# Four graph layers on eight cores: a second input tile, vectors loaded later by broadcast, one signal per graph, and a new order of all steps

## The chip, the cores and the metric

The kernel runs on the 8 cores of one Trainium2 chip. Each core has its own engines: TensorE (PE, matrix products), VectorE (DVE), ScalarE (ACT), GpSimd (POOL) and SyncE (SP), which only issues transfers. The 128 graphs are split evenly, 16 to a core, and no core talks to another. The metric is the device time of the slowest core in microseconds (us).

## The reference

Each graph has 128 nodes with 256 features `x` and a 0/1 adjacency matrix `adj`. Four graph networks follow each other, each with a residual and a layer normalisation without weights:

```
x = layernorm(x + relu(heads(tanh(adj * (xc xp^T)) xp)))       # L0: 8 heads, xp = x Wp + bp, xc = xp C
x = layernorm(x + hyper(layernorm(relu(hyper(x) W1 + b1)) W2 + b2) + x)   # L1: hyper = D^-1 H B^-1 H^T
x = layernorm(x + relu(x Wk0 + T x Wk1 + T T x Wk2 + bk))      # L2: T = adj * exp(leaky_relu(si + sj)), rows scaled to sum 1
x = layernorm(x + relu(S xg Wl + bl + xg Wr))                  # L3: xg = x * sigmoid(deg Wd + bd), S = adj * (QK QK^T), scaled rows
```

All is float32. Where accuracy needs it, the kernel splits both factors of a product into a rounded part (`_hi`) and the rest (`_lo`), and computes hi·hi + hi·lo + lo·hi.

## The kernel before

A core works on its 16 graphs in 8 pairs, `p` = 0 to 7; a tile of a pair holds both graphs beside each other, index `g`. All four layers of a pair are cut into about 90 named steps. Each engine's program is one straight list of (step, pair), sorted by the numbers in the table `PLAN` (`timetable`): they set nothing but this order. An engine takes its list strictly in order and waits in it on semaphores; pairs 0 to 7 are interleaved, some at L0 while others are at L3. `BANK` gives every product of every pair one of the 8 PSUM banks; a product waits until the last user of its bank has been read.

Names used below:

- `xp`: x Wp of L0, from `xT0_hi`/`xT0_lo`, the split of the transposed input in `xt_in`. `xp_read` (VectorE) adds the bias `bp`, `xpT_turned` transposes it, `xcT` multiplies it by C, `scores0_0` and `scores0_1` make the head scores, `mask_0` to `mask_3` (VectorE, L1029) multiply by adj, `tanh_0`/`tanh_1` follow on ScalarE, and `headsT` (L1819) ends L0's products.
- `once_...` steps prepare weights, once. `once_w_1` loads W1, W2, gamma and beta; `once_w_2` and `once_w_3` those of L2 and L3. `once_beta_turned` (L1758) is beta W2, `once_w2_sum` (L1749) the column sum of gamma W2, `once_u` (L1689) two vectors of L2.
- Vectors: `once_v` loads 4 rows of 1,026 numbers into one partition each; one-row products (`once_bp`, `once_b1`, `once_b2k`, `once_v3a`, `once_v3b`, L1701 and L1725) spread them over the 128 partitions in PSUM, and ScalarE or VectorE copies them to SBUF.
- A layer's end: `res` (residual), `layer_stats` (bn_stats for each graph, L1011), `aggregate` (L1018), `var`, `rstd` on GpSimd, `shift`, and `x_next` = `normalise` on ScalarE (L691), which writes x1 to x4, one instruction for each graph. x1 goes to `pxT` (L1663), x2 to `xT2` (L1585).
- `warm_up` (L1901): products of ones into an unused bank, 128x512 each, placed by the table like any step. Nothing reads them.

Of the kernel before, what the change touches and what calls it, by code (L numbers as in the profile page):

```python
# [35 lines left out]
VROW = 4 * D + 2  # L36
# [55 lines left out]
    "xt_loaded": [120, 707, 2486, 3015, 3766, 4316, 4877, 5477],
    "adj_loaded": [168, 216, 600, 648, 2125, 2169, 2563, 2606],
    "once_ones_r": [184],
    "once_z3_ones": [189],
    "once_v": [264],
    "once_wp_hi": [412],
    "once_w_2": [456],
    "once_wp_lo": [485],
    "xT0_hi": [499, 2264, 2807, 3527, 4101, 4669, 5269, 6166],  # L100
    "once_w_1": [504],
    "edge_w": [544, 1128, 2432, 3474, 3888, 5010, 6002, 6144],
# [13 lines left out]
    "deg_inv_1": [1046, 1459, 4092, 4182, 5017, 5854, 6727, 7143],
    "node_r": [1077, 1479, 4111, 4202, 5036, 6009, 6773, 7162],
    "once_bp": [1301],
    "once_b1": [1310],
    "once_b2k": [1318],  # L120
    "once_bp_read": [1332],
    "once_b1_read": [1340],
    "once_v3a": [1351],
    "once_v3b": [1359],
    "once_v3a_read": [1381],
    "xp_read": [1400, 2839, 4544, 6462, 8598, 11306, 13862, 16064],
    "once_b2k_read": [1431],
    "xpT_turned": [1479, 2918, 4742, 6756, 8711, 11488, 13965, 16339],
# [1915 lines left out]
```

## Time and profile before

| | us |
|---|---|
| median of 3 runs | 279.98 (279.97 to 280.01) |
| the profiled execution | 280.24 |
| its span, core 2, the slowest | 278.4 |
| spans of the eight cores | 273.4 to 278.4 |
| TensorE busy, share of the span | 258.1, 93% |
| VectorE busy, share of the span | 235.1, 84% |
| ScalarE, GpSimd busy | 163.1, 98.0 |

The span runs from the first to the last instruction of one core; the time of an execution has a little more around it. TensorE's 258.1 us include the warm-up products.

### The profile page before, as it was taken

The page shows a single profiled execution, that of the slowest core. Times are in us where ns is not written, and L with a number is a line of the kernel's source. Part 1 is how long each engine was busy: PE and PEld are TensorE (multiplying, and loading weights), DVE is VectorE, ACT ScalarE, POOL GpSimd, SP SyncE. Part 2 cuts the span into 40 slices and gives each one's busy share as a digit, 9 for nine tenths or more (in the row PEclk, how much of TensorE's full clock was granted, in tenths as well). Part 3 has the DMA queues.
Part 4 walks back from the last instruction along what each step waited for, and adds up shares of the span by engine and source line. Part 5 has one row for each costly group of instructions (what it writes and reads, how often), then busy time and mean ns, then how long its engine had stood idle before and what let it go on. Part 6 is the DMA issues. An engine that isn't in the chain of part 4 may idle for free.

```text
span 278.4 us, 5695 instructions; the slowest of 8 cores (273.4 to 278.4 us)
## 1 busy us (share of the span) xinstructions
PE 258.1 (93%) x1988; PEld 223.3 (80%) x1988; DVE 235.1 (84%) x663; ACT 163.1 (59%) x332; POOL 98.0 (35%) x134
## 2 busy tenths in 40 slices
PE   7999998999998999999989999989998999999860
PEld 5878887898896889789967888978987989887750
DVE  2442799978997898999899999999979999989593
ACT  3145746665475675687558775577655665554631
POOL 3103244241624160154451504352264163451441
PEclk9965999999999999999999999999999999999995
DMA  6970221131010010001110100000100001001102
GB/s 164 269 266 4 75 75 41 40 77 40 1 41 0 2 38 2 0 4 39 40 38 0 41 0 12 28 4 0 41 0 0 2 0 38 4 2 38 40 0 75
DMA packets 7268, 11.00 MB, mean 40 GB/s; under 512 B 580, under 2 KB 5700, under 8 KB 6984
## 3 DMA queue, kind: packets, MB, share of 16 engines
q1 hardware_dynamic: 7240, 10.64, 12.3%
q8 instruction: 16, 0.26, 0.5%
q14 instruction: 12, 0.10, 0.1%
HBM read 8.54 MB, written 2.10 MB: 38 GB/s over the span
## 4 chain that ended last, share of the span: by engine, by line
PE 53%; DVE 27%; issue 9%; ACT 7%; POOL 3%; POOLq 0%; ACTq 0%; DVEq 0%
PE psum L1575 28%; PE psum L1901 6%; DVE stats L1011 3%; PE psum L1585 2%; DVE shift L1043 2%; POOL rstd L560 2%; PE psum L1791 2%; DVE wts L1230 2%; ACT wts L691 2%; DVE att L1029 1%; DVE res L1159 1%; PE psum L1819 1%; PE psum L1663 1%; PE psum L1965 1%; PE psum L1632 1%
## 5 line engine op out<-in xcount | busy, mean ns | idle before, releaser
L560 POOL TENSOR_TENSOR rstd<-var_eps,minus_half 128x2 f32<-128x2 f32 x32 | 23.6, 738 | 42.3 <-DVE var_eps L1037 41.7
L1901 PE MATMUL psum<-ones_r 128*128 128x512 f32 x70 | 23.4, 476 | 2.0 <-DVE ones_r L1445 2.0
L691 ACT ACTIVATE x<-res,shift,rstd 128x256 f32<-128x256 f32 x32 | 17.5, 598 | 10.8 <-DVE shift L1043 10.6
L1029 DVE TENSOR_TENSOR att<-psum,adjT 128x512 f32<-128x512 f32 x32 | 20.4, 679 | 4.0 <-PE psum L1640 4.0
L1575 PE MATMUL psum<-wk_hi,xT_hi 128*128 128x258 f32 (+1 forms) x64 | 23.0, 359 | 0.7 <-DVE res L1159 0.7
L1575 PE MATMUL psum<-wk_hi,xT_lo 128*128 128x258 f32 (+1 forms) x64 | 21.6, 338 | 0.0
L1575 PE MATMUL psum<-wk_lo,xT_hi 128*128 128x258 f32 (+1 forms) x64 | 21.6, 338 | 0.0
L1901 PEld LDWEIGHTS psum<-ones_r 128*128 128x128 f32 x70 | 15.0, 230 | 5.6 <-DVE ones_r L1445 2.0
L1575 PE MATMUL psum<-w_hi,zT_hi 128*128 128x256 f32 x64 | 18.9, 295 | 0.3 <-DVE zT_lo L1006 0.2
L691 ACT ACTIVATE wts<-wts,shift,rstd 128x256 f32<-128x256 f32 x24 | 13.0, 600 | 10.4 <-DVE shift L1043 10.4
L1575 PE MATMUL psum<-w_hi,zT_lo 128*128 128x256 f32 x64 | 18.0, 281 | 0.0
L1575 PE MATMUL psum<-w_lo,zT_hi 128*128 128x256 f32 x64 | 18.0, 281 | 0.0
L609 POOL TENSOR_TENSOR xT_lo<-xt_in,xT_hi 128x512 fp32r<-128x512 f32 x8 | 10.4, 1305 | 18.2 <-ACT xT_hi L686 18.2
L618 POOL TENSOR_TENSOR x_rest<-x,b_half 128x512 f32<-128x512 f32 x8 | 10.4, 1294 | 16.8 <-DVE res L1159 15.1
L1575 PE MATMUL psum<-w_hi,pxT_hi 128*128 128x512 f32 x32 | 13.3, 415 | 1.7 <-DVE pxT_lo L1006 0.9
L1575 PE MATMUL psum<-wlr_hi,xg_hi 128*128 128x512 f32 x32 | 14.0, 437 | 0.6 <-DVE wts L1059 0.6
L1575 PEld LDWEIGHTS psum<-wk_hi,xT_hi 128*128 128x128 f32 x64 | 12.1, 188 | 2.5 <-DVE res L1159 0.9
L642 POOL TENSOR_TENSOR wts<-wts,vec 128x512 f32<-128x512 f32 x8 | 10.7, 1336 | 8.5 <-ACT wts L950 8.5
L1575 PEld LDWEIGHTS psum<-wk_hi,xT_lo 128*128 128x128 f32 x64 | 12.0, 188 | 1.5
L573 POOL TENSOR_SCALAR early<-early 128x512 f32<-128x512 f32 x8 | 4.9, 618 | 23.0 <-ACT early L875 23.0
L1575 PEld LDWEIGHTS psum<-wk_lo,xT_hi 128*128 128x128 f32 x64 | 12.1, 189 | 1.0
L1059 DVE SCALAR_TENSOR_TENSOR wts<-psum,node_r,b_bc 128x512 f32<-128x512 f32 x16 | 11.9, 746 | 1.0 <-PE psum L1575 0.6
(209 smaller groups left out, 890.0 us busy)
## 6 DMA issues: line engine op xcount, KB each, us to landing
xt_in<-in_xt SPq DMA_DIRECT2D x8, 256.0 KB, 3.2
x<-in_x SPq DMA_DIRECT2D x8, 256.0 KB, 2.8
out<-wts SPq DMA_DIRECT2D x8, 256.0 KB, 2.1
wts<-in_w SPq DMA_DIRECT2D x1, 1028.0 KB, 11.9
wts<-in_w SPq DMA_DIRECT2D x1, 1027.0 KB, 7.9
adjT<-in_adj_t SPq DMA_DIRECT2D x8, 128.0 KB, 3.9
wts<-in_w SPq DMA_DIRECT2D x1, 769.0 KB, 12.0
wts<-in_w SPq DMA_DIRECT2D x1, 384.0 KB, 3.6
```

The lines of the kernel that those rows point to most:

```text
L560: pool.tensor_tensor(rstd[k][:, :], var_eps[k][:, :], minus_half[:, :], ALU.pow) \
L609: pool.tensor_tensor(xT0_lo[:, :, :, :], xt_in[:, :, :, :], value(xT0_hi[:, :, :, :]), ALU.subtract) \
L618: pool.tensor_tensor(x1_rest[:, :, :], xs[1][:, :, :], rows(b2_half), ALU.add) \
L642: pool.tensor_tensor(rz3[:, :, 0:D], rz3[:, :, 0:D], rows(bl_bc), ALU.add).then_inc(sem("r_bias"), 1)
L691: last = act.activation(dst[:, g, :], res[k][:, g, :], ACT.Identity, scale=rstd[k][:, g:g + 1], bias=shift[k][:, g:g + 1])
L1011: last = dve.bn_stats(stats[k][:, g, :], res[k][:, g, :])
L1029: dve.tensor_tensor(att[p % 2][:, q, :, :, :], ps(f"att_{q}", p).rearrange("p (g c n) -> p g c n", g=G, c=NC), adjT[p][:, :, :].unsqueeze( ...
L1043: dve.scalar_tensor_tensor(out=shift[k][:, :], in0=mean_var[k][:, :, 0], scalar=-1.0, in1=rstd[k][:, :], op0=ALU.mult, op1=ALU.mult) \
L1059: dve.scalar_tensor_tensor(out=hid[:, g, :], in0=ps(f"hid_{g}", p), scalar=node_r[:, p, g:g + 1], in1=b1_bc[:, :], op0=ALU.mult, op1=ALU.a ...
L1230: last = dve.scalar_tensor_tensor(out=gate_arg[:, g, :], in0=wd_bc[:, :], scalar=prop[p][:, G * (P + 1) + g:G * (P + 1) + g + 1], in1=bd_b ...
L1575: last = pe.matmul(dst, a, r, start=b == 0 and j == 0, stop=b == len(lhs) - 1 and j == 2)
L1901: pe.matmul(ps("warm_up", p), ones_r[:, :], ones_r[:, :].unsqueeze(1).to_broadcast([P, 4, P]), start=True, stop=True)
```

## The change

1. `xt_in`, `xT0_hi` and `xT0_lo` get a second buffer each. A load or a split of pair p now waits for pair p-2's use, not for pair p-1's.
2. Of the vectors, only bp, bk and ab are still spread by one-row products. b1 and b2 (`v1`) and bl, Wd and bd (`v3`) are loaded from DRAM straight into all 128 partitions, 768 numbers to each, by two broadcast transfers (384 KB written by each). Their products and copies go.
3. Gamma's scaling of W2 on ScalarE (4 instructions) goes; `w2_sum` multiplies raw W2 by a broadcast column of gamma, and `w2_f` is 4 instructions on VectorE, one for each chunk.
4. `normalise` signals after each graph (semaphores x1 to x4 count two for a pair), `bn_stats` and `res1` too. `pxT` and `xT2` walk graph by graph, each behind its own wait. All other readers wait for the second graph's signal.
5. All numbers of `PLAN` and `BANK` are new. Warm-ups: 40 instead of 70. The scratch space for descriptors is set to 1,024.

```diff
-    "once_u": [1651],
+    "once_u": [1781],
+PARTS = {"x1": 2, "x2": 2, "x3": 2, "x4": 2, "res1": 2,
+         "stats0": 2, "stats1": 2, "stats2": 2, "stats3": 2,
...
-        xt_in = sb("xt_in", [P, NC, G, P])
+        xt_in = [sb(f"xt_in{k}", [P, NC, G, P]) for k in range(2)]
...
+            def once_v_1_step(n, p):
+                sp.dma_start(vec1[:, :], v1.partition_broadcast(P)).then_inc(sem("v_1"), 16)
+            def once_v_3_step(n, p):
+                sp.dma_start(vec3[:, :], v3.partition_broadcast(P)).then_inc(sem("v_3"), 16)
...
-                wait(sp, "xT0_hi", p)
-                wait(sp, "xT0_lo", p)
+                wait(sp, "xT0_hi", p - 1)
+                wait(sp, "xT0_lo", p - 1)
+                wait(sp, f"xt{p % 2}_loaded", p // 2, 16)
...
             def normalise(k, n, dst):
                 wait(act, f"shift{k}", n)
                 for g in range(G):
-                    last = act.activation(dst[:, g, :], res[k][:, g, :], ACT.Identity,
-                                          scale=rstd[k][:, g:g + 1], bias=shift[k][:, g:g + 1])
-                last.then_inc(sem(f"x{k + 1}"), 1)
+                    act.activation(dst[:, g, :], res[k][:, g, :], ACT.Identity, scale=rstd[k][:, g:g + 1],
+                                   bias=shift[k][:, g:g + 1]).then_inc(sem(f"x{k + 1}"), 1)
...
-                act.mul(gamma_h[:, :], gamma_c[:, :], 0.5).then_inc(sem("gamma_h"), 1)
-                act.wait_ge(sem("gamma_h"), 1)
-                for k in range(NK):
-                    last = act.activation(w2_f[:, k, :], w2_raw[:, k, :], ACT.Copy, scale=gamma_h[:, k:k + 1])
-                last.then_inc(sem("w2_scaled"), 1)
+                act.mul(gamma_h[:, :], gamma_c[:, :], 0.5)
+                act.mul(gamma_m[:, :], gamma_c[:, :], -0.5 / HID).then_inc(sem("gamma_h"), 1)
...
             def layer_stats(k, n):
-                wait(dve, f"res{k}", n)
-                for g in range(G):
-                    last = dve.bn_stats(stats[k][:, g, :], res[k][:, g, :])
-                last.then_inc(sem(f"stats{k}"), 1)
+                for g in range(G):
+                    wait(dve, f"res1_{g}" if k == 1 else f"res{k}", n)
+                    dve.bn_stats(stats[k][:, g, :], res[k][:, g, :]).then_inc(sem(f"stats{k}"), 1)
...
-                dve.scalar_tensor_tensor(out=w2_f[:, :, :],
-                                         in0=ps("w2_sum", 0)[:, 0:D].unsqueeze(1).to_broadcast([P, NK, D]),
-                                         scalar=-1.0 / HID, in1=w2_f[:, :, :], op0=ALU.mult, op1=ALU.add) \
-                    .then_inc(sem("w2_f"), 1)
+                for k in range(NK):
+                    last = dve.scalar_tensor_tensor(out=w2_f[:, k, :], in0=w2_raw[:, k, :], scalar=gamma_h[:, k:k + 1],
+                                                    in1=ps("w2_sum", 0)[:, 0:D], op0=ALU.mult, op1=ALU.add)
+                last.then_inc(sem("w2_f"), 1)
...
             def pxT_step(n, p):
-                wait(pe, "x1", n)
-                wait(pe, "prop_read", n)
                 claim("pxT", n)
-                for c in range(NC):
-                    for g in range(G):
+                for g in range(G):
+                    wait(pe, f"x1_{g}", n)
+                    if g == 0:
+                        wait(pe, "prop_read", n)
+                    for c in range(NC):
...
+    nc = bacc.Bacc("TRN2", target_bir_lowering=False, num_devices=CORES,
+                   dynamic_dma_scratch_size=1024)
```

What the table moves is seen in the engines' lists. First place: TensorE at pair 0's L0. In the list of before, the vectors' one-row products (from `att`) and `once_u` (L1689 to L1694) stand ahead of pair 0's xcT (here the product of xpT_hi and c_hi), and the scores (L1640) ahead of beta and w2_sum:

```order
L1725 MATMUL psum<-att,ones 128x256 x3
L1701 MATMUL psum<-att,ones 128x512
L1701 MATMUL psum<-att,ones 128x256
L1901 MATMUL psum<-ones_r 128x512 x4
L1585 MATMUL psum<-ident,xp 128x128 x4
L1901 MATMUL psum<-ones_r 128x512 x4
L1689 MATMUL psum<-wts 128x2 x2
L1692 MATMUL psum<-att,ones 128x2
L1694 MATMUL psum<-wts 128x2
L1689 MATMUL psum<-wts 128x2 x2
L1694 MATMUL psum<-wts 128x2
L1575 MATMUL psum<-xpT_hi,c_hi 128x256
```

The same place of the change, from behind `xp` of pair 0:

```order
L1861 MATMUL psum<-ones_r 128x512 x2
L1572 MATMUL psum<-ident,xp 128x128 x4
L1861 MATMUL psum<-ones_r 128x512
L1925 MATMUL psum<-inc_b,inc 128x129
L1928 MATMUL psum<-ones,adjT 128x1
L1925 MATMUL psum<-inc_b,inc 128x129
L1928 MATMUL psum<-ones,adjT 128x1
L1719 MATMUL psum<-wts 128x256 x4
L1710 MATMUL psum<-wts,gamma_m 128x256 x4
L1560 MATMUL psum<-xpT_hi,c_hi 128x256
```

The transposes of xp now follow `xp` directly; beta (L1719) and w2_sum (L1710), which need `once_w_1`, have moved ahead of xcT. `once_u`, the products of bk, `xp` of pair 1 and 4 warm-ups stand between the scores and `headsT` now.

Second place: VectorE ahead of pair 0's masks. Before, the masks (L1029) follow the preparation of wk0:

```order
L1341 COPY u_col<-psum 128x6 [waits u]
L1453 CAST wk_hi<-u_col 128x2x2 [waits wk0_hi,u_col,consts]
L1454 TENSOR_TENSOR wk_lo<-wts,wk_hi 128x2x256
L1006 TENSOR_TENSOR wk_lo<-u_col,wk_hi 128x2x2 [waits u_hi]
L1029 TENSOR_TENSOR att<-psum,adjT 128x512 [waits att] x4
```

In the change (L1019) they follow the preparation of W2, whose last instruction waits for ScalarE's `w2_hi`, and that for w2_f:

```order
L1341 SCALAR_TENSOR_TENSOR early<-wts,gamma_h,psum 128x256 [waits w2_sum]
L1341 SCALAR_TENSOR_TENSOR early<-wts,gamma_h,psum 128x256 x3
L1220 SCALAR_TENSOR_TENSOR wts<-vec,prop 128x256 [waits gate]
L1220 SCALAR_TENSOR_TENSOR wts<-vec,prop 128x256
L1158 SCALAR_TENSOR_TENSOR node_r<-prop,deg_r 128x2 [waits deg_inv]
L996 TENSOR_TENSOR w_lo<-early,w_hi 128x1024 [waits w2_hi]
L1019 TENSOR_TENSOR att<-psum,adjT 128x512 [waits att] x4
```

Third place: SyncE's transfers. Before, `once_w_2` (128x2054) is issued ahead of `once_w_1` (128x2056):

```order
L508 DMA wts<-in_w 128x768
L519 DMA xt_in<-in_xt 128x512
L503 DMA adjT<-in_adj_t 128x256 x2
L513 DMA att<-in_v 1x1026 x4
L524 DMA wts<-in_w 128x2054
L528 DMA wts<-in_w 128x2056
```

In the change:

```order
L495 DMA adjT<-in_adj_t 128x256
L520 DMA xt_in<-in_xt 128x512
L500 DMA wts<-in_w 128x768
L513 DMA att<-in_v 1x770 x2
L520 DMA xt_in<-in_xt 128x512
L495 DMA adjT<-in_adj_t 128x256
L529 DMA wts<-in_w 128x2056
L508 DMA vec<-in_v 128x768
L525 DMA wts<-in_w 128x2054
```

The adjacency comes first, a second input tile is fetched ahead of the large weights, `once_w_1` goes ahead of `once_w_2`, and the broadcast of `v3` lies between them; that of `v1` follows `once_w_3`.

## Rows read from the trace of the kernel before

**Rows 1.** Cores: span and mean granted TensorE clock.

```profile
core 2: 278.4 us, clock 0.963
core 4: 274.5 us, clock 0.985
```

**Rows 2.** Page, part 1: busy us (share of the span) and instructions.

```profile
PE 258.1 (93%) x1988; PEld 223.3 (80%) x1988; DVE 235.1 (84%) x663; ACT 163.1 (59%) x332; POOL 98.0 (35%) x134
```

**Rows 3.** Timeline, core 2, 0 to 40: start us, us, engine, line, operation.

```profile
3.82 0.36 SPq L524 DMA_DIRECT2D wts<-in_w  x1
4.22 0.43 SPq L528 DMA_DIRECT2D wts<-in_w  x1
...
8.78 0.28 PE L1575 MATMUL psum<-wp_hi,xT_lo 128*128 128x256 f32 x1
...
14.16 0.38 ACT L845 ACTIVATE bp_bc<-psum 128x256 f32<-128x256 f32 x1 [0.81 <-PE psum L1701]
...
15.20 0.68 DVE L1283 TENSOR_TENSOR xp<-psum,bp_bc 128x512 f32<-128x512 f32 x1
...
17.06 0.88 DVE L1230 SCALAR_TENSOR_TENSOR wts<-vec,prop 128x256 f32<-128x256 f32 x2 [0.91 <-ACT vec L861]
...
18.18 1.05 PE L1585 MATMUL psum<-ident,xp 128*128 128x128 f32 x4
...
27.45 1.96 PE L1640 MATMUL psum<-xcT,xpT 32*128 32x128 f32 x32
...
29.34 1.99 PE L1758 MATMUL psum<-wts 128*128 128x256 f32 x8
...
29.43 2.48 DVE L1029 TENSOR_TENSOR att<-psum,adjT 128x512 f32<-128x512 f32 x4 [3.97 <-PE psum L1640]
...
31.16 1.89 PE L1749 MATMUL psum<-early,ones 128*128 128x256 f32 x8
...
31.95 1.06 ACT L900 ACTIVATE att<-att 128x1024 f32<-128x1024 f32 x1
...
34.72 1.08 PE L1819 MATMUL psum<-att,xp 128*32 128x128 f32 x32
...
39.08 1.22 DVE L1006 TENSOR_TENSOR w_lo<-early,w_hi 128x1024 fp32r<-128x1024 f32 x1
```

**Rows 4.** Timeline, core 4, the same two products.

```profile
24.15 1.17 PE L1640 MATMUL psum<-xcT,xpT 32*128 32x128 f32 x32
...
31.10 1.08 PE L1819 MATMUL psum<-att,xp 128*32 128x128 f32 x32
```

**Rows 5.** Windows, core 2: busy (count) PE, PEld, DVE, ACT, POOL; PEclk, DMA share, GB/s.

```profile
14.00:16.00 2.00, 2.00 (x14) 1.31 (x9) 1.37 (x4) 0.78 (x2) 0.00 (x0) 0.87 1.01 316
...
28.00:30.00 2.00, 2.00 (x35) 1.83 (x28) 0.57 (x1) 1.31 (x3) 0.61 (x1) 0.72 0.00 0
```

**Rows 6.** Windows, core 4.

```profile
20.00:22.00 2.00, 2.00 (x16) 1.84 (x14) 1.11 (x3) 2.00 (x4) 0.00 (x0) 0.89 0.12 41
```

**Rows 7.** Page, part 6: loads of 1,028 KB (once_w_1) and 1,027 KB (once_w_2).

```profile
wts<-in_w SPq DMA_DIRECT2D x1, 1028.0 KB, 11.9
wts<-in_w SPq DMA_DIRECT2D x1, 1027.0 KB, 7.9
```

**Rows 8.** Windows, core 2, cut at headsT of pair 0 and xT2 of pair 7.

```profile
34.72:240.02 205.30, 197.77 (x1663) 174.21 (x1662) 190.93 (x538) 129.77 (x262) 76.99 (x98) 1.00 0.07 22
240.02:269.92 29.90, 27.73 (x160) 22.63 (x158) 24.67 (x72) 15.23 (x37) 12.56 (x16) 1.00 0.05 19
```

**Rows 9.** Windows, core 4, cut at the same two steps.

```profile
31.10:236.02 204.92, 197.73 (x1663) 174.22 (x1662) 190.18 (x538) 130.02 (x262) 77.05 (x98) 1.00 0.08 22
```

**Rows 10.** Windows, core 2, of the warm-ups' line alone: PE busy, PEld busy.

```profile
34.72:240.02 205.30, 3.47 (x11) 1.84 (x11) 1.00 0.07 22
```

**Rows 11.** Waits of TensorE, core 2, 40 to 240: total, times, longest.

```profile
PE psum L1663 <- ACT x L691: 0.5, 1, 0.5
```

**Rows 12.** Timeline, core 2, the last pair's end: two instructions with a signal each.

```profile
270.86 0.88 DVE L1308 SCALAR_TENSOR_TENSOR early<-psum,att_r,wts 128x256 f32<-128x256 f32 x2
```

More of the change, by code:

```diff
@@ L89 @@
 PLAN = {
-    "once_w_0": [72],
+    "adj_loaded": [72, 360, 672, 739, 1954, 1998, 2679, 2723],
     "once_ident0": [90],
[L92 to L102, printed above, removed]
@@ L116 @@
[L116 to L128, printed above, removed]
@@ new lines @@
+    "once_w_0": [168],
+    "once_ones_r": [183],
+    "once_z3_ones": [188],
+    "once_v": [216],
+    "inc": [324, 740, 2132, 2913, 3573, 4337, 4990, 6155],
+    "edge_n": [356, 771, 2163, 3055, 3664, 4460, 5021, 6186],
+    "edge_w": [389, 805, 2110, 3048, 3698, 4628, 5055, 6453],
+    "edge_0": [405, 891, 2271, 3105, 3714, 4541, 5071, 6236],
+    "once_w_1": [408],
+    "xT0_hi": [416, 697, 1911, 2636, 2811, 3158, 3414, 4005],
+    "edge_1": [431, 974, 2439, 3208, 3840, 4635, 5121, 6261],
@@ new lines @@
+    "inc_b": [451, 994, 2459, 3228, 3860, 4655, 5141, 6281],
+    "once_v_3": [456],
+    "xT0_lo": [487, 768, 2136, 2707, 2916, 3306, 3485, 4076],
+    "once_w_2": [504],
+    "prop": [516, 1059, 2559, 3388, 4154, 4848, 5688, 6578],
+    "once_wp_hi": [547],
+    "x0_loaded": [552, 2766, 4156, 5782, 8390, 10788, 13242, 15265],
+    "once_wp_lo": [620],
+    "once_bp": [628],
+    "prop_read": [631, 1206, 2690, 3563, 4247, 4940, 5794, 6670],
+    "once_bp_read": [669],
+    "once_c_lo": [680],
@@ new lines @@
+    "once_w1_hi": [1091],
+    "xpT_lo": [1093, 2672, 4145, 6393, 7779, 11725, 13858, 15837],
+    "once_beta_turned": [1132],
+    "once_gamma_h": [1187],
+    "once_w1_lo": [1200],
+    "xpT_read": [1235, 2743, 4276, 6465, 7850, 11961, 13939, 15909],
+    "once_w2_sum": [1305],
+    "once_beta_w2": [1325],
+    "gate_arg": [1379, 1630, 9163, 10436, 14076, 16607, 19546, 21130],
+    "gate": [1469, 9097, 10314, 13996, 16267, 19089, 20982, 23021],
+    "xcT": [1479, 2756, 4230, 6507, 8924, 11809, 13953, 16423],
@@ new lines @@
+    "once_bk_read": [1964],
[3 rows of a table added]
+    "once_u_col": [2102],
+    "tanh_1": [2114, 3592, 5133, 7285, 10218, 12600, 14598, 17260],
+    "once_wk0_lo": [2197],
+    "headsT": [2234, 3742, 5295, 7405, 10344, 12810, 14718, 18233],
+    "once_hbqk": [2254],
+    "once_wlr_hi": [2263],
+    "headsT_read": [2359, 3863, 5456, 7533, 10473, 12985, 14906, 18354],
+    "once_wqk_hi": [2409],
+    "heads": [2471, 4023, 5600, 7714, 10581, 13057, 15112, 18507],
+    "once_wlr_lo": [2499],
[8 rows of a table added]
+    "once_wqk_lo": [3088],
@@ L291 @@
-    "headsT": [3, 6, 4, 4, 4, 6, 3, 1],
[7 rows of a table removed]
-    "prop": [6, 6, 6, 2, 3, 7, 1, 4],
-    "pxT": [4, 7, 6, 7, 7, 3, 1, 5],
-    "qkT": [4, 2, 6, 2, 5, 3, 7, 3],
[8 rows of a table removed]
-    "xcT": [6, 2, 6, 4, 5, 5, 2, 2],
-    "xgT": [4, 2, 5, 2, 6, 5, 3, 7],
-    "xp": [7, 6, 7, 2, 5, 3, 0, 1],
-    "xpT": [3, 3, 6, 2, 5, 6, 0, 3],
[8 rows of a table removed]
[4 rows of a table added]
+    "beta_turned": [5],
+    "bk": [5],
+    "bp": [6],
+    "conv": [1, 6, 6, 6, 5, 5, 0, 0],
+    "gram": [5, 2, 6, 2, 0, 3, 1, 3],
+    "heads": [1, 6, 5, 6, 6, 2, 6, 5],
+    "headsT": [7, 0, 5, 5, 6, 3, 6, 5],
[7 rows of a table added]
@@ L322 @@
+    "prop": [7, 7, 4, 0, 5, 5, 0, 7],
+    "pxT": [2, 6, 0, 1, 5, 2, 2, 0],
+    "qkT": [7, 3, 3, 1, 5, 3, 1, 3],
[6 rows of a table added]
+    "xcT": [5, 4, 6, 1, 5, 1, 3, 5],
+    "xgT": [7, 3, 7, 1, 5, 2, 1, 7],
+    "xp": [7, 1, 6, 7, 3, 2, 4, 0],
+    "xpT": [6, 7, 0, 7, 3, 2, 7, 0],
[8 rows of a table added]
     "warm_up": [
-        0, 0, 0, 0, 0, 0, 0, 0, 0, 0, 0, 0, 0, 0, 0, 0, 0, 0, 0, 0, 0, 0, 0, 0, 0, 0, 0, 0, 0, 0, 0, 0, 0, 0,
-        0, 0, 0, 0, 0, 0, 0, 0, 0, 0, 0, 0, 0, 0, 0, 0, 0, 0, 0, 0, 0, 0, 0, 0, 0, 0, 0, 0, 0, 0, 0, 0, 0, 0,
@@ L430, in layers_kernel @@
         shift = [sb(f"shift{k}", [P, G]) for k in range(LAYERS)]
-        xT0_hi, xT0_lo = sb("xT0_hi", [P, NC, G, P], F32R), sb("xT0_lo", [P, NC, G, P], F32R)
+        xT0_hi = [sb(f"xT0_hi{k}", [P, NC, G, P], F32R) for k in range(2)]
+        xT0_lo = [sb(f"xT0_lo{k}", [P, NC, G, P], F32R) for k in range(2)]
         xp = sb("xp", [P, G, D])
@@ L1796, in xT2_step @@
             def xT2_step(n, p):
-                wait(pe, "x2", n)
-                turned("xT2", x2[p % 2], n, p)
+                turned("xT2", x2[p % 2], n, p, "x2")
             def hid_1_step(n, p):
```

310 lines of the change are left out of this document (132 added, 178 removed), and 214 rows, old and new, of tables (BANK, PLAN).

## The prediction

> **What bounds the kernel now.** I read the cores first [rows 1]: core 2 ends at 278.4 us, core 4 at 274.5, and core 2 had the lower mean clock. The reader should ask where these 3.9 us arise. The page [rows 2] has TensorE at 93% and VectorE at 84%, so no engine has much idle time on average, and it must be asked by stage.
>
> I cut each core at two products that both programs have: `headsT` of pair 0, where the ramp ends, and `xT2` of pair 7, where the last pairs begin to run dry. Core 2 reaches the first at 34.72, core 4 at 31.10 [rows 3, 4]. From there to the second it is 205.30 on core 2 and 204.92 on core 4 [rows 8, 9], and from the second to the end 278.45 - 240.02 = 38.4 and 274.5 - 236.0 = 38.5 [rows 1, 8, 9]. So a late ramp is handed on undiminished to the end: 3.6 us at the first cut, 3.9 at the end. The kernel is ramp + middle + end = 34.7 + 205.3 + 38.4 = 278.4.
>
> The middle is TensorE's, with VectorE close behind: of 205.30, TensorE is busy 197.77, of which the 11 warm-ups there have 3.47 [rows 8, 10]; so 194.3 is work and 11.0 us are free of it. VectorE is busy 190.93 [rows 8]. The end has 27.73 busy of 29.90 and then the last pair's chain, which no product helps.
>
> The ramp is different: on core 2 the products of pair 0's `xp` end at 8.78 + 0.28 = 9.06, but `bp` is read out of PSUM only at 14.16, `xp` gets its bias at 15.20, and its transposes run at 18.18; the scores start at 27.45 [rows 3]. No weight is waited for there: once_w_2, issued at 3.82, lands at 3.82 + 7.9 = 11.7, once_w_1 at 4.22 + 11.9 = 16.1 [rows 3, 7]. It is the order of the list that is late: one-row products, warm-ups and `once_u` stand ahead. In this stretch the granted clock fell: core 2 has 0.87 in 14 to 16 and 0.72 in 28 to 30 [rows 5], so it ran at the lower level (1.2 instead of 2.4 GHz) from about 15.5 to 29.1; core 4 has 0.89 in 20 to 22 [rows 6] and was back at the upper one at about 20.4. The scores took 1.96 on core 2 at the low level, 1.17 on core 4 at the high one [rows 3, 4]. This is the difference between the cores.
>
> **The change, part by part: the ramp.** `xp` itself starts no earlier: once_w_0 now follows two loads, and TensorE starts with 11 warm-ups. I leave its end at 9 us. The wait of 6 us for bp goes (bp's product now stands ahead of `xp`), and so the transposes run at about 10. Then TensorE's list comes to beta, which needs once_w_1, and everything behind it (w2_sum, xcT, scores, once_u, `xp` of pair 1, `headsT`) is queued behind this load. It now has 1.18 MB ahead of it and is 1.05 itself, 2.23 together; once_w_2, with 1.99 MB counted in the same way, landed at 11.7, and the stream ran at 0.30 to 0.32 MB per us [rows 5], so 2.23 MB are there at 12.5 to 13. I take 13.0; the second broadcast (`v1`) and once_w_3 come behind everything that the ramp needs.
>
> From 13.0 two chains lead to `headsT`. On VectorE's side: beta 1.99, w2_sum 1.89; w2_f in 4 instructions of 256, at the 0.88 for two of [rows 3] 1.8; w2_hi on ScalarE 1.06 (the size of `tanh`), w2_lo 1.22, masks 2.48, `tanh_1` 1.06 [rows 3]; with 0.1 for each of the four changes of engine, 24.9 at the high clock. On TensorE's side: beta, w2_sum, then the scores and `xp` of pair 1, which are what is left of core 4's 31.10 - 24.15 = 6.95 without beta and w2_sum, 3.1 [rows 4]; 7 warm-ups at 3.47/11, 2.2 [rows 10]; and xcT, once_u and bk, which I estimate at 3 by their 24 short passes: 13.0 + 3.9 + 3.1 + 2.2 + 3.0 = 25.2. They meet, which is a warning: neither can be shortened alone. The wait for once_w_1 leaves TensorE idle for about 2 us, and I expect the clock to fall around there as it did before. If all from beta to w2_sum runs at the low level, it costs 3.9 more: 28.8. The slowest of eight cores will have had most of it, as core 2 had: I take 27.6 (bounds: 24.9 with no low stretch; 33 if the low level holds until `headsT`, with the 12.2 behind the load at 1.65 times, as the scores' 1.96 to 1.17). Gain on the slowest core: 34.7 - 27.6 = 7.1 (bounds 1.7 to 9.8).
>
> The Trainium skill (TensorE: Matmul & The Clock Gate, Part 1) says that the low level is the default and that sustained activity lifts it. By that rule 30 fewer warm-ups are a risk, and it speaks against the change; it is the second rival below. Rows 5 and 6 agree that both levels occur with warm-ups present.
>
> **The middle.** What the change removes there: 11 warm-ups become 4, about 2 us of the 3.47 [rows 10], but they stood mostly where TensorE would have waited, so their going alone brings nothing. The preparation of w2_lo (1.22) has moved from VectorE's middle to its ramp, that of wk0 (about 0.85) the other way: -0.4, on the nearly full engine. The signals by graph let `pxT` and `xT2` start half a normalisation earlier, 0.55 each in 16 places; but TensorE waits for x only once in 200 us, 0.5 [rows 11]: -0.5, no more. Cost of the extra signals, one more for each pair and layer: two VectorE instructions with a signal each take 0.88 [rows 12], two of the same size with one signal also 0.88 [rows 3]; so nothing. The second input tile takes away a wait of the split of pair p for `xp` of pair p-1; these splits are on engines with room, so nothing directly, but it lets `xp` of later pairs fill holes. The rest is the new order, whose price no row shows. Its bounds: 11.0 less, if TensorE never waits (down to its 194.3); above, 5.5 more, if it meets half as many new waits again as today's. I take a fifth of the free time for everything, -2.3: 203.0. Near to today's, since VectorE's 191 leave a shuffled list little room.
>
> **The end.** The same steps in almost the same order; 6 warm-ups ahead of the last qkT are 2. The `xT2` of pair 7 may start a little earlier by graph. -0.2: 38.2.
>
> **Elsewhere at nothing:** the shorter scratch space (all transfers in rows 7 are SyncE's, 0.4 us to issue [rows 3], and in the ramp only a handful are issued; at 0.1 more for each of ten it would be hidden by 10 us of queue); ScalarE loses some copies, but is 59% busy [rows 2].
>
> **Sum:** 27.6 + 203.0 + 38.2 = 268.8 for the span, and 280.24 - 278.4 = 1.8 around it: 270.6 for a profiled execution. The median of the runs was 0.26 below the profiled one: 270.4.
>
> **Rivals.**
> 1. *The new order frees the middle.* Pair 1's `xp` is now done long before the holes of 30 to 60 us. Middle 199, ramp 26: 26 + 199 + 38.2 + 1.6 = 264.8. For it: 11 us are free. Against: VectorE at 93% of the middle.
> 2. *The low clock stays through the ramp on one core.* Fewer warm-ups, a wait for once_w_1, small products of `once_u` behind it: `headsT` at 32 to 33, and a middle of 203 to 205: 32.5 + 204 + 38.2 + 1.6 = 276.3, 275 to 278. For it: core 2's 13.6 us at the low level. Against: beta and w2_sum are long, dense products, which stood nowhere in that stretch.
> 3. *The end on the other side: the broadcast transfers are slow.* `v3` reads one row of DRAM 128 times. VectorE's list has the gate's argument, which needs it, ahead of w2_f and the masks; so `headsT` waits for it too. If the transfer ran on a single one of the 16 DMA engines, 0.39 MB at a sixteenth of 0.31 MB per us is 20 us, so it would land at 34, and w2_f to `tanh_1` behind it (7.9) bring `headsT` to 42: 42 + 203 + 38.2 + 1.6 = 284.8. It decides against the change once `v3` lands later than about 29. For it: the four one-partition loads of `v` are the only ones of such a kind, and no row shows their landing. Against: each partition still gets 3 KB in one piece, as the loads of [rows 7] do 8 KB. The Trainium skill (DMA: Bandwidth & Descriptors, "Why a DMA increments its semaphore by 16 and not by 1") says that the outermost dimension of both sides sets the number of engines, and 16 divides 128; by it the landing is near 14.5 and this rival falls.
> 4. *No gain:* the new middle is longer by what the ramp gains (212), 280. Against: the middle was 205 on both cores whatever the ramp did [rows 8, 9], and the list that fills it is no longer in its work.
>
> **How the numbers follow.** Forecast, 266.5 to 274: 0.64. Rival 1: 0.09. Rival 2: 0.14. Rival 3 and like things: 0.05. Rival 4 and a slower order: 0.08, half of it beyond today's time. The time is that of the likeliest, 270.4. The range reaches to most of rivals 1 and 2: 265 to 277. 0.2% (0.56 us) is what a measurement can tell: faster 0.89, same 0.03, slower 0.08.
>
> **What the profile of the changed kernel would show.** Transposes of `xp` at about 10, beta starting with once_w_1's landing at 12.5 to 13.5, scores at 17 to 20, `headsT` of pair 0 at 25 to 29 on all cores; from there 201 to 205 to the last `xT2`, and 38 to the end. A low clock beyond 25 us would mean rival 2; a gate argument (L1220) waiting for a transfer, rival 3; a middle below 200, rival 1. I would be wrong in mechanism if `headsT` came early and the end did not follow it.

## The result: slower, because TensorE ran at a third clock level

| | before | changed |
|---|---|---|
| median of 9 runs, us | 279.98 | 283.29 (282.96 to 283.87) |
| ratio | | 1.0127, 95% interval 1.009 to 1.0165 |
| profiled execution / span, us | 280.24 / 278.4 | 283.26 / 281.1 |
| headsT of pair 0, core 2 | 34.72 | 29.05 |
| from there to xT2 of pair 7 | 205.30 | 213.93 |
| from there to the end | 38.4 | 38.1 |

I had predicted 270.4 (265 to 277), faster with 0.89. The kernel is 1.3% slower, with the whole interval above 1. The end came as forecast (38.2) and the ramp 1.5 us behind its forecast (27.6); the middle was forecast at 203.0. The changed kernel had cores with the mean clock that the third level described below gives (0.87 to 0.88) in all of its 16 executions, and of the other kernels some executions had them, which the ratios leave out: the kernel before in five of seven on the chip of E5 to E8 (292.8 to 293.1 us; the other two took 279.9 and 280.1), in three of seven on that of E13 to E15 and in none of 22 on those of E1 to E4 and E9 to E12, E3 in two of six (297), E4 in one of eleven (296) and E13 in one of four (297).

The cores come first again; where core 4 was 3.9 us ahead of core 2 [rows 1], all are now alike and all have a low mean clock (span and mean granted clock of each core in the profiled execution of the changed kernel; in most others two or four cores, in neighbouring pairs, kept 0.97 to 0.99 and needed 263 to 268 us beside the 279 to 281 of the rest):

```profile
core 0: 281.1 us, clock 0.879
core 1: 280.9 us, clock 0.879
core 2: 281.1 us, clock 0.874
core 3: 280.3 us, clock 0.878
core 4: 279.4 us, clock 0.878
core 5: 280.0 us, clock 0.877
core 6: 281.0 us, clock 0.874
core 7: 280.2 us, clock 0.877
```

The windows of core 2 show when (columns as in rows 5):

```profile
12.00:14.00 2.00, 2.00 (x15) 1.64 (x14) 1.23 (x4) 1.84 (x5) 0.00 (x0) 1.00 0.92 305
14.00:16.00 2.00, 2.00 (x11) 1.77 (x10) 1.71 (x4) 0.66 (x2) 0.00 (x0) 1.00 0.92 318
16.00:18.00 2.00, 2.00 (x14) 1.77 (x12) 1.73 (x7) 0.95 (x2) 0.00 (x0) 0.98 1.06 343
18.00:20.00 2.00, 1.97 (x36) 1.46 (x35) 1.74 (x6) 1.61 (x3) 0.00 (x0) 0.81 1.04 327
...
22.00:24.00 2.00, 2.00 (x6) 1.62 (x6) 2.00 (x6) 0.00 (x0) 2.00 (x2) 0.50 0.91 180
...
60.00:100.00 40.00, 40.00 (x316) 36.13 (x316) 34.13 (x98) 21.74 (x41) 11.39 (x17) 0.81 0.03 8
150.00:170.00 20.00, 20.00 (x140) 18.01 (x140) 18.82 (x50) 13.81 (x27) 4.70 (x7) 0.81 0.09 27
176.00:178.00 2.00, 2.00 (x18) 1.90 (x16) 1.80 (x8) 1.10 (x2) 0.62 (x1) 0.90 0.41 123
178.00:200.00 22.00, 22.00 (x172) 19.73 (x171) 19.88 (x53) 15.34 (x32) 9.01 (x11) 1.00 0.01 3
```

PEclk is 1.00 to 17.8, then 0.81, which is neither of the two values of before (1.00 and 0.50, of which [rows 5] show the mixtures). There is a stretch of 0.50 inside it (21.6 to 28.5 on core 2), and from 177.1 on it is 1.00. In 60 to 100 TensorE is never idle, so the clock sets the pace. The stages, to be held against [rows 8]:

```profile
29.05:242.98 213.93, 213.62 (x1656) 191.09 (x1656) 188.22 (x534) 129.64 (x262) 75.46 (x97) 0.87 0.06 19
```

TensorE was busy for 197.77 of 205.30 before, at 1.00; now 213.62 of 213.93 at a mean of 0.87, with seven instructions fewer. What 0.81 costs is read from `xp`, 12 products of 256 columns (timeline of core 2, changed kernel):

```profile
9.15 0.28 PE L1560 MATMUL psum<-wp_lo,xT_hi 128*128 128x256 f32 x1
...
10.33 0.28 PE L1560 MATMUL psum<-wp_hi,xT_lo 128*128 128x256 f32 x1
...
25.20 0.41 PE L1560 MATMUL psum<-wp_lo,xT_hi 128*128 128x256 f32 x1
...
27.33 0.41 PE L1560 MATMUL psum<-wp_hi,xT_lo 128*128 128x256 f32 x1
...
30.49 0.30 PE L1560 MATMUL psum<-wp_lo,xT_hi 128*128 128x256 f32 x1
...
31.82 0.30 PE L1560 MATMUL psum<-wp_hi,xT_lo 128*128 128x256 f32 x1
```

Ten products later each time: one starts every 0.118 us at 1.00, every 0.213 at 0.50, every 0.133 at 0.81. So 0.81 costs 13% here, less than the 23% of the clocks' ratio: half of the 0.213 at 0.50 would be 0.107, and at 1.00 a product takes 0.118, so the clock is not all that it waits for there. From 29.05 to 177 there are 148 us at 0.81; at 13% they would have been 131, 17 less.

In the ramp the steps came where they were put:

```profile
11.47 0.66 PE L1572 MATMUL psum<-ident,xp 128*128 128x128 f32 x4 [0.39 <-DVE xp L1273]
...
13.24 1.97 PE L1719 MATMUL psum<-wts 128*128 128x256 f32 x8
15.05 1.89 PE L1710 MATMUL psum<-wts,gamma_m 128*128 128x256 f32 x8
...
18.42 1.37 PE L1627 MATMUL psum<-xcT,xpT 32*128 32x128 f32 x32
...
20.90 2.48 DVE L1019 TENSOR_TENSOR att<-psum,adjT 128x512 f32<-128x512 f32 x4
...
24.93 0.38 ACT L852 ACTIVATE bk_bc<-psum 128x256 f32<-128x256 f32 x1 [3.21 <-PE psum L1701]
25.21 1.05 ACT L857 ACTIVATE att<-att 128x1024 f32<-128x1024 f32 x1
26.16 1.04 ACT L891 ACTIVATE att<-att 128x1024 f32<-128x1024 f32 x1
...
29.05 1.25 PE L1779 MATMUL psum<-att,xp 128*32 128x128 f32 x30
```

The reader should see two things: beta and w2_sum, 3.7 us of full-precision products on real weights, stand together at the full clock, and 0.81 begins less than 1.5 us behind them (trace records of the clock, 17.2 to 18.0 on all eight cores). And `tanh` did not wait for the masks (done at 23.4) but for the reading of bk ahead of it on ScalarE. This cost `headsT` nothing: the second half of `tanh` ended at 27.2, while TensorE worked on `xp` of pair 1 and four warm-ups until 29.05.

### The profile page after: what moved, and what is told of

Same layout as the page of the kernel before. It is cut to its first block, busy times and chain, and to the rows that moved or that the text cites. A ratio compares the mean times of both kernels' runs of the same rounds, so it can differ in the third digit from the quotient of the medians.

```text
span 280.9 us, 5607 instructions; the slowest of 8 cores (279.4 to 281.1 us)
## 1 busy us (share of the span) xinstructions
PE 267.4 (95%) x1950; PEld 234.5 (83%) x1950; DVE 233.8 (83%) x665; ACT 161.6 (58%) x327; POOL 98.0 (35%) x134
## 4 chain that ended last, share of the span: by engine, by line
PE 78%; issue 8%; DVE 7%; POOL 3%; ACT 2%; POOLq 0%; ACTq 0%; DVEq 0%
PE psum L1560 43%; PE psum L1572 4%; PE psum L1627 4%; PE psum L1861 3%; PE psum L1651 3%; PE psum L1779 3%; PE psum L1913 3%; PE psum L1612 3%; PE psum L1619 2%; PE psum L1925 2%; PE psum L1728 2%; PE psum L1752 2%; PE psum L1803 1%; PE psum L1701 1%; PE psum L1928 1%
## 5 line engine op out<-in xcount | busy, mean ns | idle before, releaser
L561 POOL TENSOR_TENSOR rstd<-var_eps,minus_half 128x2 f32<-128x2 f32 x32 | 22.5, 706 | 32.9 <-DVE var_eps L1027 32.5
L1560 PE MATMUL psum<-wk_hi,xT_hi 128*128 128x512 f32 (+1 forms) x64 | 24.4, 381 | 0.0
L1560 PE MATMUL psum<-wk_lo,xT_hi 128*128 128x512 f32 (+1 forms) x64 | 22.6, 354 | 0.0
L1560 PE MATMUL psum<-wk_hi,xT_lo 128*128 128x512 f32 (+1 forms) x64 | 22.6, 353 | 0.0
L1019 DVE TENSOR_TENSOR att<-psum,adjT 128x512 f32<-128x512 f32 x32 | 20.5, 681 | 2.0 <-PE psum L1627 2.0
L569 POOL TENSOR_TENSOR y<-y,bk_bc 128x512 f32<-128x512 f32 x8 | 9.5, 1191 | 18.1 <-ACT y L968 18.1
L1861 PE MATMUL psum<-ones_r 128*128 128x512 f32 x40 | 13.7, 481 | 2.0 <-DVE ones_r L1430 2.0
L1560 PE MATMUL psum<-w_hi,pxT_hi 128*128 128x512 f32 x32 | 14.6, 457 | 0.0
L1049 DVE SCALAR_TENSOR_TENSOR wts<-psum,node_r,vec 128x512 f32<-128x512 f32 x16 | 11.8, 746 | 2.2 <-PE psum L1560 2.2
L1560 PEld LDWEIGHTS psum<-w_hi,zT_hi 128*128 128x128 f32 x64 | 13.4, 209 | 0.3 <-issue 0.2
L1560 PE MATMUL psum<-w_lo,pxT_hi 128*128 128x512 f32 x32 | 13.6, 424 | 0.0
```

The lines of the kernel that those rows point to most:

```text
L561: pool.tensor_tensor(rstd[k][:, :], var_eps[k][:, :], minus_half[:, :], ALU.pow) \
L569: pool.tensor_tensor(y0[:, :, 0:D], y0[:, :, 0:D], rows(bk_bc), ALU.add).then_inc(sem("y0_bias"), 1)
L1019: dve.tensor_tensor(att[p % 2][:, q, :, :, :], ps(f"att_{q}", p).rearrange("p (g c n) -> p g c n", g=G, c=NC), adjT[p][:, :, :].unsqueeze( ...
L1049: dve.scalar_tensor_tensor(out=hid[:, g, :], in0=ps(f"hid_{g}", p), scalar=node_r[:, p, g:g + 1], in1=b1_bc[:, :], op0=ALU.mult, op1=ALU.a ...
L1560: last = pe.matmul(dst, a, r, start=b == 0 and j == 0, stop=b == len(lhs) - 1 and j == 2)
L1861: pe.matmul(ps("warm_up", p), ones_r[:, :], ones_r[:, :].unsqueeze(1).to_broadcast([P, 4, P]), start=True, stop=True)
```

## The experiments

Each experiment's edit is to the changed kernel unless said otherwise; (-) is the time that stood in the table, (+) the new one. Before took 280.0 in the set of E1 to E4, 280.65 in that of E9 to E12 and 280.78 in that of E13 to E15. Each set ran on a chip of its own, and the changed kernel was run again only on that of E9 to E12; where E1 to E8 and E13 to E15 are compared with its 283.3, the chips differ.

**E1, both products later.**

```diff
-    "once_beta_turned": [1132],
-    "once_w2_sum": [1305],
+    "once_beta_turned": [2121],
+    "once_w2_sum": [2144],
```

(Their readers follow, four warm-ups there go.) 

> The changed kernel with once_beta_turned and once_w2_sum and their four followers moved behind once_u_col, where four warm-ups stood, so that nothing dense and full-precision stands between xpT and xcT of pair 0. Theory A (the 0.8125 clock is set off by the two long fp32 products on all cores at 13 to 17 us): the third clock level is gone on every core, the middle falls from 214 to about 199 to 203, the kernel takes 266 to 272 us. Theory B (any unbroken TensorE work at the full clock in the ramp sets it off): 0.8125 from about 18 to 25 us on all cores as before, 280 to 284 us. Theory C (the denser middle, whatever the ramp does): 0.8125 starts later than 30 us, but the time stays at 279 to 284.

Measured: 272.94 us, ratio 0.9744 [0.9702, 0.9787]. No 0.81 on any core. Middle 199.97 on core 0:

```profile
18.00:30.00 12.00, 11.98 (x67) 10.52 (x68) 4.47 (x13) 5.28 (x8) 4.27 (x3) 0.50 0.74 189
33.78:233.75 199.97, 197.28 (x1656) 172.82 (x1656) 188.53 (x539) 129.28 (x263) 74.99 (x97) 1.00 0.07 20
```

The new middle is not slow: it is 5 us shorter than before's. The ramp lost 5 us, as the clock was at 0.50 until 31.6, 2 us ahead of `headsT`. Theories B and C fall as they stood, but the low clock came in as a second difference.

**E2, no warm-ups at the start** (the first 14 dropped). 

> The changed kernel without its first 14 warm-ups, so that TensorE has done little when beta and w2_sum come. Theory A: if these two products then run at the half clock, they set nothing off; the ramp is 3 to 6 us longer (headsT of pair 0 at 30 to 34) and the middle 199 to 203: 270 to 276 us. Theory C: 0.8125 comes all the same, the time is 285 to 290 us.

Measured: 271.34, ratio 0.9682 [0.9655, 0.971]; no 0.81; on core 2 `headsT` at 31.28 and a middle of 198.57. The same products, in the same order, ran at half speed:

```profile
15.00 3.76 PE L1714 MATMUL psum<-wts 128*128 128x256 f32 x8
```

Only on core 0 did both have the 1.97 and 1.89 of the full clock; on the other seven all or most of beta ran at half speed. So neither the products nor the list are enough. It fits that most cores have to run them at the full clock; how many, this run does not show.

**E3, the new code with the old table.** 

> The changed code (two input tiles, vectors by broadcast loads, signals one graph at a time) with the table of times and of banks of before, the new loads put in by hand. If the table alone does it (theories A to C): no 0.8125 on any core, and the time is that of before within 1.5 us, 278.5 to 281. If the signals or the loads do it: 0.8125 appears, and the time is above 286, as a ramp of 34 us would stand ahead of a middle of 214 to 221.

Measured: 281.98, ratio 1.0061 [1.0039, 1.0082], 1 us above the expected range; 1.00 or 0.50 only in the profile; middle 205.03 on core 7, against 205.30 before. In the profiled execution the signals by graph, the second tile and the broadcast loads change nothing in the middle, so the gain in the middle at 1.00 is the table's. The loss is so only in the main: this kernel, too, had two cores with a mean clock of 0.87 in two of six executions, where the kernel before had none in 15 on the same chip. Whether the new code has a part in that is not shown.

**E4, the kernel before with both products early.**

```diff
-    "once_w_2": [456],
-    "once_w_1": [504],
+    "once_w_1": [456],
+    "once_w_2": [504],
-    "once_beta_turned": [2086],
-    "once_w2_sum": [2291],
+    "once_beta_turned": [1368],
+    "once_w2_sum": [1460],
```

(The gamma scaling and both readers move with them.) 

> The kernel before with once_w_1 loaded ahead of once_w_2, and gamma_h, beta and w2_sum put ahead of the transposes of pair 0 instead of behind the masks; the middle's table is that of before. Theory A: this kernel now shows 0.8125 as the changed one does, its middle grows from 205 to above 215, and it takes 288 to 296 us. Theory C (it is the changed kernel's denser middle that does it): no 0.8125, 278 to 282 us.

Measured: 279.83, ratio 0.9992 [0.9966, 1.0018]. Theory A, as it stood, missed: no 0.81 in the profile. The time is the one of theory C, against which E1 had already spoken. But the two products do not stand together here, since w2_sum waits for ScalarE's scaling; core 2, where both ran at the full clock:

```profile
16.82 1.99 PE L1750 MATMUL psum<-wts 128*128 128x256 f32 x8
...
19.59 1.89 PE L1741 MATMUL psum<-early,ones 128*128 128x256 f32 x8
```

On core 0 beta had 3.65, at half speed, and on six of the eight cores at least part of it ran so. This left open whether it is the data, the form of the products, or their standing together.

**E5, the same instructions on ones.**

```diff
-                    last = pe.matmul(ps("beta_turned", 0)[:, 0:D], beta_c[:, k:k + 1].to_broadcast([P, P]),
-                                     w2_raw[:, k, :], start=k == 0, stop=k == NK - 1)
+                    last = pe.matmul(ps("beta_turned", 0)[:, 0:D], ones[:, :],
+                                     ones[:, :].unsqueeze(1).to_broadcast([P, 2, P]), start=k == 0, stop=k == NK - 1)
```

(w2_sum likewise.) 

> The changed kernel with beta and w2_sum computed from a tile of ones: the same 16 full-precision instructions in the same place, but both operands are 1.0 throughout (this leaves the true beta and column sums out of the result). If it is their data, switching in all products, that sets off the 0.8125 clock: no third level, 266 to 271 us. If it is the instructions, whatever they multiply: 0.8125 from 17 to 18 us on nearly all cores, 282 to 284 us.

Measured: 268.28 (267.51 to 269.27), 15 us less than the changed kernel, with not one instruction moved. It is the data. Of which products, this run does not part: the 512 that each column sum of ones now gives stands in every entry of the folded W2 as well, so W2's products in the middle multiply nearly constant numbers too. E6 and E10 do part it. All cores have 0.978 to 0.986. On core 1:

```profile
14.00:18.00 4.00, 4.00 (x22) 3.37 (x20) 3.72 (x10) 1.88 (x4) 0.00 (x0) 1.00 0.99 296
28.36:227.03 198.67, 197.23 (x1655) 172.83 (x1655) 186.11 (x534) 128.63 (x262) 74.79 (x97) 1.00 0.07 21
```

TensorE is as full in 14 to 18 as in the changed kernel, and the clock stays at 1.00.

**E6, products of ones in their place** (E1 with 18 warm-ups at 1132 to 1140 and 1305 to 1313). 

> The kernel of e1_late_beta with 18 warm-ups (products of ones at one pass each, about the same 4 us of TensorE) where beta and w2_sum stood. If any dense stretch at 13 to 17 us sets the third level off (theory B): 0.8125 from 17 to 18 us, 283 to 287 us. If it needs the real full-precision products (theory A): clock 1.0 or 0.5 only, 268 to 275 us.

Measured: 271.75; no 0.81, on a chip on which even the kernel before had it in five of seven executions. Theory B falls: a full stretch of TensorE is not enough.

**E7, w2_sum alone later** (beta at 1132, w2_sum at 2144). 

> The changed kernel with beta left in its place and only w2_sum moved behind once_u: half of the dense full-precision stretch. Theory A with a dose: either still 0.8125 (282 to 284 us, half is enough) or no longer (268 to 272 us, it takes the two back to back). Theory C had nothing to say here: 0.8125 in both cases.

Measured: 269.59 (269.21 to 270.67); no 0.81 on any core, middle 199.99 on core 0.

**E8, both behind headsT of pair 0** (2238, 2240), w1_lo and the gate's second argument behind the masks. 

> The changed kernel with beta and w2_sum right behind headsT of pair 0, and w1_hi, w1_lo and the gate's arguments behind the scores' and masks' chain instead of ahead of it. headsT of pair 0 should then come at 20 to 26 us. If the two products set the third level off wherever they stand at the full clock on all cores: 0.8125 from about 30 us, 276 to 282 us. If only there in the ramp: 1.0 in the middle, 262 to 268 us.

Measured: 273.37 (272.69 to 276.09), outside both ranges. `headsT` came at 24.9 to 28.8, and there was no 0.81, but the work moved out of the ramp lies in the middle (203.84 on core 0), and in two of the four runs a core lost more to 0.50 (mean clock 0.957 and 0.962). The reader should stop at the two products, core 0:

```profile
27.26 2.00 PE L1714 MATMUL psum<-wts 128*128 128x256 f32 x8
29.09 1.89 PE L1705 MATMUL psum<-wts,gamma_m 128*128 128x256 f32 x8
```

```profile
40.00:200.00 160.00, 157.83 (x1352) 137.74 (x1351) 150.31 (x427) 102.82 (x208) 57.51 (x77) 1.00 0.06 17
```

They stand together, on real data and at the full clock, on all eight cores, and set nothing off. So the pair is not enough wherever it stands; the place counts as well. At least three things differ there from the ramp, and no run parts them: beta starts at 25.9 to 29.8 over the cores, counted from each core's first instruction, and at 12.6 to 13.4 in the changed kernel; TensorE had 0.50 until shortly before (26.65 on core 0); and the loads of weights are nearly over (DMA share 0.03 in 28 to 30, against 0.92 to 1.06 in 12 to 18). The loads alone are not enough either, since E5 has them.

**E9, the changed kernel again,** beside E10 to E12. 

> The changed kernel as it stands, on the chip that runs the three variants of this set, so that their clocks are compared on one chip. Expected as measured before: 0.8125 on most cores from 17 to 18 us, mean clock 0.874 to 0.883 on them, 283 to 284 us. If this chip does not set it off, 266 to 271 us, and the variants beside it say nothing on the cause.

Measured: 283.56 (283.29 to 284.52), with 0.81 in all six executions.

**E10, real data in one pass.** As E6, but the 18 products are

```diff
-                pe.matmul(ps("warm_up", p), ones_r[:, :], ones_r[:, :].unsqueeze(1).to_broadcast([P, 4, P]),
-                          start=True, stop=True)
+                pe.matmul(ps("warm_up", p), wp_hi[:, 0, 0:P], wp_hi[:, :, :], start=True, stop=True)
```

> As e6_ones_in_place, but the 18 products that stand in for beta and w2_sum multiply the rounded weights Wp (real data, one pass) instead of ones. If real data in any dense product is enough: 0.8125 from 17 to 18 us, 283 to 287 us. If it takes full-precision products: as e6, 270 to 273 us.

Measured: 287.37, against 271.75 of E6. 0.81 is back, so the full-precision form is not needed either: theory A falls in this part, and what is left is dense products of real data (18 of them, 4.4 us). E6 and E10 differ in nothing else but the chip, and by the kernel before (0.81 in five of seven executions on the chip of E6, in none of seven on that of E10) the chips would differ the other way. In this execution four cores have it and four have not:

```profile
core 0: 285.0 us, clock 0.878
core 1: 284.2 us, clock 0.880
core 2: 269.6 us, clock 0.978
core 3: 271.4 us, clock 0.971
core 4: 285.2 us, clock 0.881
core 5: 284.3 us, clock 0.879
core 6: 268.2 us, clock 0.984
core 7: 267.8 us, clock 0.984
```

This is the cleanest price, one program in one execution; the middle of core 0 and of core 6:

```profile
32.86:246.82 213.96, 213.29 (x1655) 190.31 (x1655) 191.24 (x539) 130.48 (x263) 74.77 (x97) 0.87 0.06 19
```

```profile
30.12:230.09 199.97, 197.29 (x1655) 172.75 (x1655) 188.52 (x539) 129.26 (x263) 74.95 (x97) 1.00 0.07 20
```

**E11, beta alone later** (2121; w2_sum at 1305). 

> The other half of e7_w2_sum_late: w2_sum stays in its place and beta moves behind xp of pair 1. If it is the length of the unbroken full-precision stretch (3.7 us in the changed kernel, 1.9 here): no 0.8125, 267 to 271 us. If w2_sum alone is what does it: 0.8125, 282 to 284 us.

Measured: 270.01, ratio 0.9616 [0.9571, 0.966]; no 0.81 in four executions, on the chip on which E9 had it in six of six. With E7: either half is harmless alone.

**E12, spread, meant to be best.** Beta 1715, xp of pair 1 at 1720, once_u, bk and w2_sum behind `headsT`; tanh ahead of bk's reading. 

> A version meant to beat both: beta between the scores and xp of pair 1, once_u, bk and w2_sum behind headsT of pair 0, and on ScalarE the two halves of tanh ahead of what waits for once_w_2 and bk. headsT of pair 0 at 20 to 24 us instead of 27 to 29, a middle of 202 to 205 (3.5 us of products moved into it), no 0.8125 because no two full-precision products stand together: 263 to 269 us. If either alone sets it off: 276 to 282.

Measured: 271.86, ratio 0.9687 [0.9638, 0.9735]; a miss upwards. `headsT` came at 20.14 on core 2, but the middle took 209.45 with 205.61 busy, one TensorE wait of 1.6 and one of 1.3 stood in it, and 6.8 us of it ran at 0.50 (25.8 to 29.2 and 42.8 to 46.2). Work put behind a mark does not disappear, and TensorE is the bound from there on.

**E13, a gap.** Nine warm-ups at 1135 to 1143, between the two products. 

> The changed kernel with nine warm-ups (products of ones, about 1.9 us) between beta and w2_sum, both of which stay in the ramp at the full clock. If it is the unbroken 3.7 us of real data: no 0.8125, 268 to 272 us. If it is their sum within the ramp: 0.8125 from about 18 us, 284 to 286 us.

Measured: 269.87, ratio 0.9608 [0.9575, 0.9642]. Core 0, both products at the full clock, with products of ones between them:

```profile
12.86 1.97 PE L1714 MATMUL psum<-wts 128*128 128x256 f32 x8
14.48 2.44 PE L1856 MATMUL psum<-ones_r 128*128 128x512 f32 x9
16.76 1.89 PE L1705 MATMUL psum<-wts,gamma_m 128*128 128x256 f32 x8
```

```profile
18.00:20.00 2.00, 2.00 (x13) 1.50 (x11) 1.31 (x4) 0.60 (x1) 0.00 (x0) 1.00 0.92 314
```

2 us more work in the ramp, and the kernel is 13 us faster than the changed one in three of four executions. So it is their standing together rather than their sum. The gap does not exclude 0.81, however: the fourth execution took 297.29, with mean clocks of 0.87 on cores 4 and 5 and 0.81 on cores 6 and 7, and there is no trace of it.

**E14, w2_sum behind the scores** (1716), xp of pair 1 at 1720, bk's reading at 2116. 

> The changed kernel with beta in its place, w2_sum between the scores and xp of pair 1, and bk read behind both halves of tanh. Real dense work is then spread over 13 to 22 us, at most about 3.4 us of it together (w2_sum and xp). If only the stretch ahead of the scores matters: no 0.8125, headsT of pair 0 at 24 to 27 us, 265 to 269 us. If the 3.4 us together set it off as the 3.7 did: 0.8125 from about 22 us, 280 to 283 us.

Measured: 268.7 (268.11 to 269.27), ratio 0.957 [0.9545, 0.9596]; no 0.81.

**E15, E11 with bk out of tanh's way** (once_bk at 1950, its reading at 2116). 

> The kernel of e11_beta_late with once_bk behind xp of pair 1 and its reading behind both halves of tanh, which stood queued behind it. No 0.8125, as in e11; headsT of pair 0 earlier by the 1 to 2 us that tanh waited: 266 to 270 us. If TensorE's own list bounds the ramp: as e11, 269 to 271 us.

Measured: 268.12 (266.61 to 272.63), ratio 0.9532 [0.9447, 0.9617], the lowest median of all. Core 0, without any 0.50 ahead of the end:

```profile
21.32 1.06 ACT L852 ACTIVATE att<-att 128x1024 f32<-128x1024 f32 x1 [0.50 <-DVE att L1014]
...
25.87 1.08 PE L1774 MATMUL psum<-att,xp 128*32 128x128 f32 x32
```

`tanh` now waits for the masks (idle 0.50) and starts 3.9 us earlier than in the changed kernel. But `headsT` is at 25.8 to 30.2 over the cores, on the slowest no earlier than in E11 (30.0), as it stands behind beta in TensorE's list; the part of the expectation that TensorE's own list bounds the ramp is the one that these rows bear out. The middle is 198.67 on core 0. E14 and E15 beat the kernel before by 4 to 5% on the same chip, and lie 15 us below the changed kernel's time on others.

## Why the prediction was wrong, step by step

- **Where the difference between the cores arises, and that it is handed on:** right. In E15 core 0 has `headsT` 4.3 us ahead of core 5 (25.87 and 30.16) and ends 4.4 ahead (262.7 and 267.1).
- **The ramp's order, right in place and nearly in size.** Beta 13.0 forecast, 13.24 measured; scores 17 to 20, 18.42; `headsT` 27.6, 27.2 to 29.1. Inside, 2 us of idle TensorE and then the low clock were put around the wait for once_w_1. There was no such wait (once_w_1, issued at 3.62, landed 8.5 later, and TensorE was busy up to beta); 0.50 came at 21.6 to 28.5, and the slowest core is 1.5 later.
- **The broadcast loads (rival 3):** they landed 10.1 us (`v3`, issued at 4.09, so at 14.2) and 14.4 us (`v1`) after issue, and nothing in the ramp waited for them. That this rival would fall was right.
- **The failed step: "I take a fifth of the free time for everything, -2.3: 203.0."** The middle measured 213.9. Its size supposed the 1.00 of [rows 8]; at 1.00 the new order has 198.7 (E5, E15) to 200 (E1, E10 core 6), which is rival 1's 199, not my 203. At 0.81 it has 213.9. So two misses: the order's gain was 6.6 and not 2.3, and 15.3 came on top (213.93 - 198.67, E5), where the price of 13% on 148 us gives 17. The clock of the middle was a term that the prediction put at nothing: its bounds left TensorE's 194.3 us of work as they were. Without 0.81 the kernel takes 268.3 (E5), inside the range, but partly by luck: a ramp 0.8 longer (28.36 on its core 1) and a middle 4.3 shorter than forecast.
- **Rival 4 (no gain, 280)** named the sum and the wrong cause: it is no slower order. Rival 2 looked for a clock loss, but at 0.50 and in the ramp.
- **The end:** 38.2 forecast, 38.1 measured.
- **What I had in hand.** The Trainium skill (TensorE: Matmul & The Clock Gate, Part 1) tells of a limiter that takes a whole die to 13/16 of the clock once three of its cores run dense matmuls, holds it while the load lasts, and is not set off by operands of all zeros or all ones. The same page's "Why this matters for your kernels" says to expect that clock for all-core work. The trace of before, all cores at 1.00 or 0.50 for 280 us of dense work, spoke against it, and I let it drop. It should have been a rival; an upper bound of its price, an estimate from the page's 1.95 GHz, is the ratio to 2.4. The level (0.81) and the exception for ones (E5, E6 against E10) agree with the traces. Three things do not: the kernel before, nearly as dense, did not set it off in its trace and in most executions; it ended at about 177 us while TensorE was still full; and in E10 cores 2, 3, 6 and 7 went free, so a die was not taken as a whole.

What is shown: the middle's loss is the 0.81 clock (E10, two cores of one execution). In the changed kernel it takes the 3.7 us of beta and w2_sum together in that place of the ramp: with one or both moved away it is gone (E11 on the same chip; E7 and E1), with ones between them it is gone in three of four executions (E13), and what counts is their data (E6 against E10, and E5). Not shown: what else that place has, since the same pair behind `headsT` sets nothing off (E8); what sets 0.81 off in the executions of the kernel before, E3, E4 and E13 that had it without this stretch; why cores go free in neighbouring pairs; and whether E14 and E15, eight executions on one chip, are safe on every chip. Why it ends at 177 is open too, but what TensorE does there seems not to decide it: on all 20 cores that have it in the traces of the changed kernel (two executions) and of E10, 158.9 to 160.5 us lie between its start and its end, alike to 0.01 within each neighbouring pair. That it can hold longer is seen from the mean clocks of 0.81 over whole spans in E13.

## What to carry to other kernels

A table of times moves not only waits but also the load: where all cores reach a block of dense products with real data early in the kernel, look at the granted clock behind it before believing a sum made at 1.00. Here it helped to halve the block, to move it, or to part it by products of ones. And when a kernel gets slower with no idle time anywhere, read PEclk first and the waits second.

## What the runs showed of the hardware

- A third granted level, 0.81, on all eight cores in the trace of the changed kernel, from 17.2 to 18.0 us until 176.3 to 177.3; a stretch of 0.50 lies inside and 0.81 comes back after it. From start to end it took 159.1 to 159.5 us, and 158.9 to 160.5 in the traces of E9 and E10.
- Its frequency differs from chip to chip: the kernel before had it in five of seven, three of seven, none of seven and none of 15 executions on four chips.
- At 0.81 a chain of 256-column products is slower by 13%, at 0.50 by 80%.
- 18 products whose results nothing reads cost 15.6 us more with weights than with ones (E10 and E6, on two chips), so timing with constant data can mislead by 5%.
